# Attention scores on two double PSUM slots in turn, each head on its own half of the TensorE rows

**Trace summary.** One profiled execution on the slowest core, in us unless ns is written; L12 is line 12 of the kernel. 1 busy time (PEld: TensorE's weight loads), 2 busy tenths in 40 slices (PEclk: granted clock), 3 DMA queues, 4 the chain that ended last, 5 costly groups with the idle time before them and its releaser, 6 DMA issues.

```text
span 2958.7 us, 54135 instructions
## 1 busy us (share of the span) xinstructions
PE 2439.5 (82%) x16608; PEld 1700.5 (57%) x16608; DVE 2492.0 (84%) x10934; ACT 1385.2 (47%) x2359; POOL 246.0 (8%) x254
## 2 busy tenths in 40 slices
PE   5989889899989338888888888888888888888879
PEld 3444444344444237666676776666667767666667
DVE  4777778778777799999899999998999999989982
ACT  3878778788788322332423423324234133232331
POOL 0000000000000011010110110101101101011010
PEclk9999999999999759889898998898989988989979
DMA  5000000000010000000000000000000000000000
GB/s 153 5 1 4 1 5 4 1 4 4 1 61 1 4 1 1 9 8 2 9 1 9 9 2 9 8 2 9 1 9 9 2 9 8 2 9 2 7 8 4
DMA packets 36414, 29.65 MB, mean 10 GB/s; under 512 B 22256, under 2 KB 35568, under 8 KB 35824
## 3 DMA queue, kind: packets, MB, share of 16 engines
q1 hardware_dynamic: 36080, 25.73, 2.8%
HBM read 21.53 MB, written 4.19 MB: 9 GB/s over the span
## 4 chain that ended last, share of the span: by engine, by line
PE 43%; DVE 40%; issue 8%; ACT 4%; DVEq 3%; DMA 1%; SPq 0%; ACTq 0%; POOL 0%; POOLq 0%
PE pair L891 11%; PE pair L970 8%; PE pair L872 8%; PE pair L982 7%; DVE hot_p L751 6%; DVE hot_w L755 5%; DVE sc L643 3%; DVE best_at L647 3%; DVE chunks L804 3%; PE pair L1016 3%; DVE best_at L641 2%; DVE hot_f L749 2%; DVE best L645 2%; PE pair L957 2%; DVEq L585 2%
## 5 line engine op out<-in xcount | busy, mean ns | idle before, releaser
L891 PE MATMUL pair<-qT,gates 128*128 128x512 f32 (+3 forms) x1536 | 612.7, 526 | 103.6 <-DVE low_now L586 102.0
L982 PE MATMUL pair<-wup_sb,chunks 128*128 128x256 f32 x2048 | 511.4, 394 | 130.7 <-DVE chunks L804 95.6
L458 ACT ACTIVATE chunks<-pair 128x512 f32<-128x512 f32 x256 | 153.1, 598 | 965.8 <-PE pair L970 965.6
L982 PEld LDWEIGHTS pair<-wup_sb,chunks 128*128 128x128 f32 x2048 | 389.0, 195 | 242.6 <-DVE chunks L804 131.3
L970 PE MATMUL pair<-xnT,wdT 128*128 (+1 forms) x2048 | 489.0, 382 | 0.0
L891 PEld LDWEIGHTS pair<-qT,gates 128*128 128x128 f32 x1536 | 252.4, 196 | 357.0 <-issue 191.5
L586 DVE CUSTOM_DVE_ANT_0 masked<-pair,sign 128x512 f32<-128x512 f32 (+7 forms) x512 | 388.3, 758 | 67.4 <-issue 0.5
L401 ACT ACTIVATE masked<-masked,low_now 128x512 f32<-128x512 f32 (+7 forms) x512 | 396.0, 773 | 82.5 <-DVE low_now L586 69.8
L970 PEld LDWEIGHTS pair<-xnT,wdT 128*128 128x128 f32 x2048 | 386.7, 191 | 66.3 <-issue 17.7
L444 ACT ACTIVATE gates<-pair 128x512 f32<-128x512 f32 x256 | 270.8, 1058 | 267.6 <-PE pair L957 267.3
L957 PE MATMUL pair<-hot_w,hot_p 80*128 80x32 f16 x8192 | 253.5, 181 | 165.2 <-DVE hot_w L755 164.4
(11 more groups left out here) (115 smaller groups left out, 2817.3 us busy)
## 6 DMA issues: line engine op xcount, KB each, us to landing
gates<-in_L_attn_inputs_dram SPq DMA_DIRECT2D x4, 1024.0 KB, 9.5
wup_sb<-in_L_ffn_W_down_dram SPq DMA_DIRECT2D x1, 4096.0 KB, 18.5
wup_sb<-in_L_ffn_W_up_dram SPq DMA_DIRECT2D x1, 4096.0 KB, 12.3
x_in<-in_L_attn_inputs_dram SPq DMA_DIRECT2D x16, 256.0 KB, 2.8
out_dram<-y SPq DMA_DIRECT2D x16, 256.0 KB, 2.2
wvu_sb<-in_L_attn_WV_up_dram SPq DMA_DIRECT2D x1, 1024.0 KB, 18.9
wvd_sb<-in_L_attn_WV_down_dram SPq DMA_DIRECT2D x2, 512.0 KB, 18.9
wqk<-in_L_attn_WQ_dram SPq DMA_DIRECT2D x16, 64.0 KB, 2.2
```

The source lines that it names most:

```text
L891: last = nc.tensor.matmul(pair[k][:, c + at:c + at + m], kz[:, odd, h, i * P:(i + 1) * P], qT[:, odd, i * P + at:i * P + at + m], start=Tr ...
L982: last = nc.tensor.matmul(pair[3][:, j * 512:j * 512 + E], gated[:, s % 2, f % UNIT, j * P:(j + 1) * P], wup_sb[:, f, :], start=(f == 0), ...
```

**Starting point.**

| What | Value |
|---|---|
| Time, median of three runs | 2957.82 us (2952.65 to 2958.3) |
| Profiled execution: its own time, and its span | 2960.49 us, 2958.7 us |
| PE (TensorE matmul), whole span | 2439.5 us, 82% |
| DVE (VectorE), whole span | 2492.0 us, 84% |
| ACT (ScalarE), whole span | 1385.2 us, 47% |
| Line 891, score matmuls | 1536 instructions, 612.7 us busy |
| Line 872, projections | 512 instructions, 248.2 us busy |
| Line 586, masked scores on DVE | 512 instructions, 388.3 us busy |
| Line 401, exponential on ACT | 512 instructions, 396.0 us busy |
| Line 391, sign on ACT | 448 instructions, 286.9 us busy |
| Line 372, starts between 500 and 1000 us | 16, the first at 509.9 us and the last at 945.6 us |

**Reference program.**

```python
xn = _layernorm(x, axis=-1)
Q = jnp.einsum('bse,ned->nbsd', xn, WQ)
K = jnp.einsum('bse,ned->nbsd', xn, WK)
scores = jnp.einsum('nbsd,nbSd->nbsS', K, Q) / jnp.sqrt(jnp.float32(d))
scores = jnp.triu(scores)
scores = jnp.where(scores == 0, jnp.finfo(jnp.float32).min, scores)
attn = jax.nn.softmax(scores, axis=-1)
v_down = jnp.einsum('nbss,nbsd->nbsd', attn, inp_down)   # the diagonal of attn
...
g = _silu(_L0_ffn_ref(xn, ...))                          # product-key experts
x = x + s * g
```

**Change tried.** The three single slots and the projection slot become two double slots, pairs (0, 1) and (2, 3), used in turn. Both heads of a block row are computed in one visit v: for the wide rows (i under 4) each head has a pair of its own, for the narrow rows both heads share one pair, 512 columns each, and the other pair of the double slot takes the projections of the next turn. The rows come in the order 0, 1, 4, 2, 5, 3, 6, 7. The two heads' matmuls contract over 64 rows each, head 0 over partitions 0 to 63 and head 1 over 64 to 127, so the keys are stored once, without zeros, and VectorE alone copies them. For the rows 4, 5 and 6 one sign and one mask instruction serve both heads; row 7 has no sign instruction, and row 0 of head 0 now has one. Ahead of visits 1 and 6, TensorE does two further 512-column matmuls whose result nothing reads. `scores_ready` counts visits and not blocks.

```diff
--- before.py
+++ after.py
@@ -67,24 +67,41 @@
 INPUT_AT, FIRST_VALUES_AT = 8, 12
 BLOCKS = 2 * SB
 
-QUERY_AT, QUERY_TAKEN_AT, KEY_AT, KEY_TAKEN_AT = (3, 4), 3, (7, 8), 8
-SIGNED = [n for n in range(BLOCKS) if n not in (0, 15)]
+ORDER = (0, 1, 4, 2, 5, 3, 6, 7)
+STEPS = (0, 1, 2, 3, 4, 5, 6, 6)
+FREED_AT = (-4, 0, 2, 4, 6, 8, 10, 10)
+WIDE = SB // 2
+UNSIGNED = 7
+QUERY_AT, KEY_AT, QUERY_TAKEN_AT, KEY_TAKEN_AT = 2, 4, 5, 10
+WARM_AT = (1, 6)
 SCORE_CREDIT = 5
 MASK_SLOTS = 4
 
 
-def score_slot(n):
-
-    if n < SB:
-        return (0, 1, 3)[n % 3], 0
-    return (3, 0, 1)[(n - SB) // 2 % 3], n % 2 * 512
-
-
-def slot_before(n):
-
-    if n < SB:
-        return n - 3 if n >= 3 else (-5, -3, -1)[n]
-    return n - 6 if n >= SB + 6 else SB - 3 + (n - SB) // 2
+def pairs_of(odd, step):
+
+    return (0, 1) if (odd + step) % 2 == 0 else (2, 3)
+
+
+def score_slot(v, h, odd):
+
+    mine = pairs_of(odd, STEPS[v])
+    if ORDER[v] < WIDE:
+        return mine[h], 0
+    return mine[1 if v == SB - 1 else 0], h * 512
+
+
+def projected(odd):
+
+    return pairs_of(odd, STEPS[QUERY_AT])[1]
+
+
+def signs_before(v, h=0):
+
+    return sum(2 if i < WIDE else 1 for i in ORDER[:v] if i != UNSIGNED) + h
+
+
+SIGNS = signs_before(SB)
 
 
...
-        kz = gates[:, :, :].rearrange("p f t -> p (f t)")[:, 0:4 * S].rearrange("p (o h s) -> p o h s", o=2, h=2)
+        kT = gates[:, :, :].rearrange("p f t -> p (f t)")[:, 0:2 * S].rearrange("p (o s) -> p o s", o=2)
...
@@ -369,46 +385,46 @@
 
             def take_queries(it, odd):
                 act.wait_ge(proj_ready, it * 2 + 1)
-                nc.scalar.mul(qT[:, odd, :], pair[2][:, :], -float(D) ** -0.5).then_inc(q_taken, 1)
-
-            def take_keys(it, odd):
-                act.wait_ge(proj_ready, it * 2 + 2)
-                act.wait_ge(keys_zeroed, 1)
-                nc.scalar.copy(kz[D:P, odd, 1, :], pair[2][D:P, :]).then_inc(k_taken[1], 1)
+                nc.scalar.mul(qT[:, odd, :], pair[projected(1 - odd)][:, :], -float(D) ** -0.5).then_inc(q_taken, 1)
 
             def attend(p, last):
                 for b in range(B):
                     it, odd = p * B + b, b % 2
 
                     def signs(n):
-                        if n not in SIGNED:
+                        v, h = n // 2, n % 2
+                        i = ORDER[v]
+                        w = S - i * P
+                        if i == UNSIGNED or (i >= WIDE and h):
                             return
-                        w = S - n // 2 * P
-                        act.wait_ge(scores_ready, it * BLOCKS + n + 1)
-
-                        act.wait_ge(masked_ready, it * BLOCKS + n - 3 + SCORE_CREDIT)
-                        k, c = score_slot(n)
-                        nc.scalar.activation(sign[:, n % MASK_SLOTS, 0:w], pair[k][:, c:c + w], ACT.Sign).then_inc(signs_ready, 1)
-
+                        act.wait_ge(scores_ready, it * SB + v + 1)
+
+                        act.wait_ge(masked_ready, it * BLOCKS + n - 3 + (i >= WIDE) + SCORE_CREDIT)
+                        k, c = score_slot(v, h, odd)
+                        if i < WIDE:
+                            nc.scalar.activation(sign[:, n % MASK_SLOTS, 0:w], pair[k][:, c:c + w], ACT.Sign
+                                                 ).then_inc(signs_ready, 1)
+                        else:
+                            nc.scalar.activation(sign[:, n % MASK_SLOTS:n % MASK_SLOTS + 2, 0:w],
+                                                 pair[k][:, :].rearrange("p (h c) -> p h c", h=2)[:, :, 0:w], ACT.Sign
+                                                 ).then_inc(signs_ready, 1)
 
                     act.wait_ge(stats_kept[odd], (p * (B // 2) + b // 2) * 3)
                     signs(0)
                     for n in range(BLOCKS):
-                        i, h = n // 2, n % 2
+                        i, h = ORDER[n // 2], n % 2
                         w = S - i * P
-                        signs(n + 1)
+                        if n + 1 < BLOCKS:
+                            signs(n + 1)
                         act.wait_ge(masked_ready, it * BLOCKS + n + 1 + SCORE_CREDIT)
                         nc.scalar.activation(masked[:, n % MASK_SLOTS, 0:w], masked[:, n % MASK_SLOTS, 0:w], ACT.Exp,
                                              bias=low_now[:, odd, i, h:h + 1], scale=-1.0,
                                              accum_out=sum_now[:, odd, i, h:h + 1]).then_inc(exp_done, 1)
                         if n == QUERY_TAKEN_AT and not (last and b == B - 1):
                             take_queries(it + 1, 1 - odd)
-                        if n == KEY_TAKEN_AT and not (last and b == B - 1):
-                            take_keys(it + 1, 1 - odd)
 
...
@@ -549,7 +565,7 @@
             dve.wait_ge(xnT_ready, NT // 4)
             def take_keys(it, odd):
                 dve.wait_ge(proj_ready, it * 2 + 2)
-                nc.vector.tensor_copy(kz[0:D, odd, 0, :], pair[2][0:D, :]).then_inc(k_taken[0], 1)
+                nc.vector.tensor_copy(kT[:, odd, :], pair[projected(1 - odd)][:, :]).then_inc(k_taken, 1)
 
             def keep_diagonal(n, odd):
 
@@ -557,7 +573,7 @@
                 nc.vector.tensor_tensor_reduce(
                     out=on_diag[:, n % MASK_SLOTS, :], in0=masked[:, n % MASK_SLOTS, 0:P], in1=ident[:, :],
                     scale=1.0, scalar=0.0, op0=ALU.mult, op1=ALU.add,
-                    accum_out=diag_now[:, odd, n // 2, n % 2:n % 2 + 1]).then_inc(diag_done, 1)
+                    accum_out=diag_now[:, odd, ORDER[n // 2], n % 2:n % 2 + 1]).then_inc(diag_done, 1)
 
             def attend(p, last):
                 for b in range(B):
@@ -565,26 +581,38 @@
 
                     dve.wait_ge(stats_kept[odd], (p * (B // 2) + b // 2) * 3)
                     for n in range(BLOCKS):
-                        i, h = n // 2, n % 2
+                        v, h = n // 2, n % 2
+                        i = ORDER[v]
                         w = S - i * P
                         at = it * BLOCKS + n
 
-                        dve.wait_ge(exp_done, at + 1)
-                        k, c = score_slot(n)
-                        zeros = sign[:, n % MASK_SLOTS, 0:w]
-                        if n in SIGNED:
-                            dve.wait_ge(signs_ready, it * len(SIGNED) + SIGNED.index(n) + 1)
-                            nc.vector.tensor_scalar(zeros, zeros, 0.0, BIG, ALU.is_equal, ALU.mult)
+                        k, c = score_slot(v, h, odd)
+                        slot = n % MASK_SLOTS
+                        if b == 0 and n in (0, 1, 2):
+                            dve.wait_ge(exp_done, at + (1, 1, 2)[n])
+                        if i < WIDE:
+                            dve.wait_ge(signs_ready, it * SIGNS + signs_before(v, h) + 1)
+                            nc.vector.tensor_scalar(sign[:, slot, 0:w], sign[:, slot, 0:w], 0.0, BIG, ALU.is_equal, ALU.mult)
+                        elif h == 0 and i != UNSIGNED:
+                            dve.wait_ge(signs_ready, it * SIGNS + signs_before(v) + 1)
+                            nc.vector.tensor_scalar(sign[:, slot:slot + 2, 0:w], sign[:, slot:slot + 2, 0:w], 0.0, BIG,
+                                                    ALU.is_equal, ALU.mult)
+                        elif h == 0:
+                            dve.wait_ge(scores_ready, it * SB + v + 1)
+                            nc.vector.tensor_scalar(sign[:, slot:slot + 2, 0:w],
+                                                    pair[k][:, :].rearrange("p (h c) -> p h c", h=2)[:, :, 0:w], 0.0, BIG,
+                                                    ALU.is_equal, ALU.mult)
+                        if n >= MASK_SLOTS or b > 0:
+                            dve.wait_ge(exp_done, at + 1)
+                            if n >= MASK_SLOTS:
+                                keep_diagonal(n - MASK_SLOTS, odd)
+                            else:
+                                keep_diagonal(n - MASK_SLOTS + BLOCKS, 1 - odd)
+                            dve.drain()
                         else:
-                            dve.wait_ge(scores_ready, at + 1)
-                            nc.vector.tensor_scalar(zeros, pair[k][:, c:c + w], 0.0, BIG, ALU.is_equal, ALU.mult)
-                        if n >= MASK_SLOTS:
-                            keep_diagonal(n - MASK_SLOTS, odd)
-                        elif b > 0:
-                            keep_diagonal(n - MASK_SLOTS + BLOCKS, 1 - odd)
-                        dve.drain()
+                            dve.drain()
                         nc.vector.tensor_tensor_reduce(
-                            out=masked[:, n % MASK_SLOTS, 0:w], in0=pair[k][:, c:c + w], in1=zeros,
+                            out=masked[:, n % MASK_SLOTS, 0:w], in0=pair[k][:, c:c + w], in1=sign[:, slot, 0:w],
                             scale=1.0, scalar=3.0e38, op0=ALU.add, op1=ALU.min,
                             accum_out=low_now[:, odd, i, h:h + 1]).then_inc(masked_ready, 1)
```

(60 more changed lines are left out.)

**Forecast.** ScalarE and VectorE, handing blocks to and fro, were to become the limit: ScalarE's 22.6 us, about 24.5 with gaps, 2 us for late slots, about 26.4 us a turn; 32 times 2.65 us less gives 2870 us, range 2800 to 2965.

**Effect.** The kernel needs nearly the same time, 0.48% more.

The changed kernel takes 2971.59 us (median of six runs, 2969.18 to 2974.35) against 2958.06 us for the kernel before (median of six, 2952.65 to 2962.31). The ratio is 1.0048, 95% interval 1.0035 to 1.0061: 13.5 us slower. The profiled execution has a span of 2970.6 us.

What follows compares the result with a forecast made beforehand.

Steps and rivals of the forecast that it cites:

- TensorE was said to set the pace of the old kernel: Attention turns before the change: score matmuls and projections make 82% of the chain of waits.
- The base from which the gain was counted: An attention turn before the change: 29.05 us, holding about 23.2 us of ScalarE and 22.2 us of VectorE.
- The forecast turn of 26.4 us: An attention turn after the change: about 26.4 us, 2.65 us less in each of 32 turns.
- TensorE at some 22 us of a turn: TensorE after the change: scores 15.5 to about 10.5 us, unread matmuls give back 3.4 us; falls below ScalarE.
- ScalarE at 22.6 us busy: ScalarE per turn: loses the 1.01 us key copy, gains a 1.03 us sign, three merged signs save about 0.2 each.
- The waits of late slots: Key projection (3.4 us) waits for queries and delays row 3, unread matmuls delay row 1: 2 us on both.
- the 24.5 us that the sum started from: ScalarE's 22.6 us of a turn with short gaps, estimated at 2 us: about 24.5 us.
- The clock: Way to end slower: halves don't overlap (3020 us with serial halves) or TensorE gets 1.2 GHz more often; slower 0.21.
- The floor: Attention turn after the change: ScalarE and VectorE, handing each block to and fro, become the limit.

**Why the prediction was wrong.**

Predicted were 2870 us (2800 to 2965), measured 2971.59 us: 0.48% slower (0.35 to 0.61%) than 2958.06 us.

The main cause: the change took 8.6 us of score matmuls off TensorE in each turn (612.7 to 339.0 us in 32 turns) and put 3.9 us of unread ones in, but it put the work of a turn on one loop of waits through TensorE, ScalarE and VectorE, and that loop (27.9 us) is longer than the turn before (27.5 us). Both projections now stand as whole pieces of 3.7 us between score rows; the key projection starts only when ScalarE has taken the queries, which it does after block 5, 1.28 us after TensorE has nothing else to do; row 3 comes behind it, and VectorE sits idle for 1.50 us before row 3. With the queries taken two blocks earlier, after block 3, and nothing else touched, the kernel took 2916.4 us, 0.9868 of the kernel before; that place alone is worth 53 us, four times the loss. Copying the keys one block earlier instead gave 2941.5 us (26 us), and letting VectorE read row 0 of head 0 itself, without ScalarE's sign, 2949.2 us (16 us): three places on the same loop, each by itself enough to undo the loss.

Point by point:

- TensorE was said to set the pace of the old kernel, with 82% of the chain of waits. This step failed as to size. The stretch read (709 to 740 us) held a piece at the 1.2 GHz level; in a steady turn at full clock (571 to 599 us) TensorE's matmuls have 59% of the chain. There was much less of a TensorE bound to remove.
- The base from which the gain was counted, a turn of 29.05 us. This step failed. That is the mean of two kinds of turn: 27.5 us inside a pair of heads, and 33 to 34 us where the program goes on to the next pair, in which TensorE waits and ScalarE loads a table (1.28 us). The forecast turn of 26.4 us was set against the mean, where it had to be set against 27.5: 1.1 us of gain and not 2.65.
- TensorE at some 22 us of a turn, score matmuls at 10.5 us with an overlap short of a factor of two: measured 22.3 and, in a steady turn, 18.5 before and 9.9 after (10.6 as the mean of all 32 turns, with the pieces at the lower clock). The halves overlap almost fully: the eight row 0 instructions of both heads take 1.99 us instead of 3.4. The terms of that sum make 20.8 us and not 22; the size came right all the same, by 0.5 us each more for projections and unread matmuls and by the short matmuls of the triangle, which were not in it.
- ScalarE at 22.6 us busy: measured 22.5. The sum went from a mean of 23.2 down by 0.6; a steady turn went from 23.4 down by 0.9. Left out was the last row's sign instruction, which goes too.
- The waits of late slots, 2 us of a turn. This step failed as to size. The places were half right: the key projection behind the taking of the queries was named, and was the main one. The unread matmuls ahead of row 1 were named too; that was wrong, as they are not on the chain of waits, and without them no turn inside a pair got shorter than 28.3 us. The sign of row 0 at the start of the turn (1.47 us of waiting) and the key copy right after the late row 3 were not in the sum at all. Measured against the 24.5 us that the sum started from, the waits are 3.4 us of the 27.9 us turn. These 1.4 to 1.5 us and the 1.5 us by which the base was too long make 3 us of a turn, or 97 us in 32 turns, of the 102 us between forecast and measurement.
- The clock: the way to end slower that was named was a lower clock or halves that don't overlap. Neither came: a granted clock of 0.95 after, 0.94 before. But the clock is what the unread matmuls hold up: without them the kernel took 3039 us at a clock of 0.84.
- The floor: ScalarE and VectorE, handing each block to and fro, were to become the limit. In the changed kernel they did not. With the queries taken earlier, a steady turn is 26.4 us, the number that was forecast for the change; cutting both projections to half, with the queries taken late, gave 26.55 us in a turn at full clock. By the chain of waits at 26.4 us, the handing of blocks between ScalarE and VectorE holds that turn, with the key copy (1.1 us) still on it; no run took that apart. That the number is the one forecast is chance as far as the runs show, since it was worked out from other waits.

What stays open: what holds the turn at 26.4 us, as no run put two of the edits together; which part of the 5 to 6 us that every step to the next pair of heads costs, in both kernels, is the branch, the table load or the clock; and what the overlap of the heads is worth by itself, since the run with the heads' matmuls in another order in the source showed the same order on TensorE.

**What to carry to other kernels.**

When an engine's work is cut, look in the timeline of one steady turn for the loop that goes through all engines, and add up the blocks that stay on it whole: here a 3.7 us projection ahead of the next row, an operand taken two blocks late, a copy placed after a stall and not in it. Cheap constants (when a result is taken) can outweigh the large edit; here one of them moved 53 us. And compare like turns: the mean of 27.5 and 33.5 us turns is the base of neither.

**What the runs showed of the hardware.**

- Two 64-row f32 matmuls on different halves of the rows ran almost fully at once: eight 512-column instructions took 1.99 us, and four that use all 128 rows took 1.94 us in the same trace.
- Taking out the four unread matmuls of a turn (about 3.9 us) moved the granted clock between 500 and 1000 us from 0.95 to 0.84. Row 0, after waits of 2.71 and 0.61 us at the turn's end, then took 3.68 us instead of 1.99, which is the 1.2 GHz level. Work whose result nobody reads was worth 69 us, (1.028 - 1.0048) x 2954, in this order of the work.
